# Two row chunks in turns at the start of a graph and expert network on eight cores

## The chip, the cores and the metric

The kernel runs on the 8 cores of one Trainium2 chip, as one program with other data on each core. The time is the device time of one execution, in microseconds, that of the slowest core. Before the change, three runs gave 577.80, 577.88 and 579.49 us; the median is 577.88 us.

## The reference, cut to what matters

N is 4096 nodes, D is 128 features, and `adj` is a sparse 4096 x 4096 matrix, used as dense:

```python
x = x + gnn0(layernorm(x), x2, adj, adj)     # the part that the change touches
x = x + ffn0(layernorm(x))                   # the upper half of the tokens by a router weight
x = x + sens(adj) @ (layernorm(x) @ W + B)   # sens: exp(-2 (1/r - 1)^2) where 0 <= r < 1
x = x + moe(layernorm(x))                    # 8 experts, the best 2 by a gate

def gnn0(x1, x2, G1, G2):                    # G1 = G2 = adj
    for b, xb in ((0, x1), (1, x2)):
        ax = G @ xb
        h = ax + (1 + eps[b]) * ax
        for i in range(3):
            h = relu(h @ W[b][i].T + bias[b][i])
        out[b] = h
    return concatenate(out) @ Wm.T + bm
```

## The kernel before, in words

Each core computes the whole first layer for all 4096 rows, since the router of the second layer ranks all tokens, and then the last two layers for its own 512 rows.

**Tiles and units.** The rows are cut into 8 chunks (c = 0 to 7) of 512, the sum over the 4096 columns into 32 tiles of 128. Two neighbouring tiles of `adj` are one load, `raw`, of 128 x 1024 fp32 (0.5 MB). A unit is such a pair for one chunk: (c, p) with p = 0 to 15. There are 128 units, in the order of n = 16 c + p. Fp32 products are made of three fp32r ones: ScalarE rounds `raw` to `ahi` (line 560), VectorE takes the rest `alo` (line 821), and the same is done with x (normalized, branch 0) and x2 (branch 1), which gives `xhi` and `xlo`. TensorE then does, for both branches and both tiles, three matmuls of 128 x 512 (lines 1219 to 1221, in `split3`): 12 a unit. A chunk sums into two PSUM banks, `MAIN[c]`: banks 6 and 7 for even chunks, 0 and 1 for odd ones.

**The x parts.** x and x2 are prepared in 8 groups of four tiles. VectorE takes statistics (lines 827, 830), GpSimd the scales (`x_scale`, lines 415 to 419), ScalarE the normalized x (line 550, four times) and the hi parts (lines 542, 553), GpSimd the lo parts (lines 424, 430). Unit (0, p) needs group p // 2 (line 1226). Later chunks find all groups made.

**Queues and order.** There are four `raw`, four `ahi` and four `alo` buffers. Each engine works through a list written out by hand. SyncE issues all DMAs (lines 324 to 359): the load of unit n waits until VectorE has finished unit n - 4 (`lo_ready`), `ahi` waits until TensorE has finished unit n - 4 (`unit_done`). Other work stands in these lists at fixed units of a chunk:

- SyncE: the parts of x and x2 in the first units, the small rows at n = 9, the weights `wp1` and `wp` at n = 10 (1.2 MB); from chunk 1 on loads and stores of `sens` at p = 4 to 6 and 2 to 4, loads of raw expert weights (`stage`, line 316) at p = 7, 8, 11, and stores of their parts at p = 10, 12, 14 (lines 319 to 322), which wait for GpSimd's `plo` (line 486).
- TensorE: the three layers of chunk c - 1 behind units p = 2, 5, 8 of chunk c (`layer`), the merge behind p = 11.
- ScalarE: the sums' hi parts at p = 2 (line 623), layer outputs at p = 6, 9, 12 (lines 629, 632). VectorE: the sums' lo parts at p = 3 (line 903), layer lo parts at p = 7, 10 (line 908), the residual at p = 15 (line 851), norm, state, router, statistics of the chunk at p = 2, 8, 9, 13 of the next chunk.
- GpSimd: after the x groups it waits for the weights and splits `upw` (lines 443, 445), subtracts for `gnnW` (447), waits for VectorE's scaling of the first layer (`w0_scaled`, lines 974 to 981, behind unit 12) and makes six `ghi` and six `glo` parts (451, 455). Then, for each chunk, it splits the expert weights `phi`, `plo` (484, 486), and takes the scale of the norm (`scale`, 459 to 461), which waits for VectorE's residual.

At the start TensorE does branch 1 of units 0 and 1, then branch 0 of both, then unit by unit.

Of the kernel before, what the change touches and what calls it, by code (L numbers as in the profile page):

```python
# [23 lines left out]
def build_program(nc, adj_tiles, x_in, x2_in, wpack_in, rows_in, moe_w1_in, moe_w2_in, sens_dram, parts_dram, out, cols, first_cols, rows):  # L24
# [5 lines left out]
    ALU = mybir.AluOpType  # L30
# [3 lines left out]
    P = 128  # L34
# [3 lines left out]
    CW = 512  # L38
# [4 lines left out]
    XG = [(0, 4), (4, 8), (8, 16), (16, 24), (24, 32)]  # L43
# [16 lines left out]
    LAYER_AT = (2, 5, 8)  # L60
    MERGED_AT = {c: (11 if c < NC - 1 else 10) for c in range(1, NC)}
# [11 lines left out]
    with ctx:  # L73
# [184 lines left out]
        hi_ready, lo_ready, unit_done = sem("hi_ready"), sem("lo_ready"), sem("unit_done")  # L258
        ghi_ready, glo_ready, mhi_ready, mlo_ready = sem("ghi_ready"), sem("glo_ready"), sem("mhi_ready"), sem("mlo_ready")
# [8 lines left out]
        ones_col = sem("ones_col")  # L268
# [20 lines left out]
        def _(sp):  # L289
# [33 lines left out]

            load_x(0)
            load_x2(0)
            for c in range(NC):
                for p in range(NU1):
                    n = c * NU1 + p
                    if n >= A1:

                        sp.wait_ge(lo_ready, n - (A1 - 1))
                    sp.dma_start(raw[n % A1][:, :], adj_tiles[n, :, :]).then_inc(adj_in[n % A1], 16)
                    if n == 1:
                        load_x(1)
                        load_x2(1)
                        load_x(2)
                    if n == 3:
                        load_x2(2)
                    if n == 4:
                        load_x(3)  # L340
                    if n == 5:
                        load_x2(3)
                    if n == 6:
                        load_x(4)
                    if n == 7:
                        load_x2(4)
                    if n == 9:
                        sp.dma_start(rw[:, :], rows_in[0, :].partition_broadcast(P)).then_inc(rw_in, 16)
                    if n == 10:
                        sp.dma_start(wp1[:, :], wpack_in[:, 0:first_cols]).then_inc(wp_in, 16)  # L350
                        sp.dma_start(wp[:, :], wpack_in[:, first_cols:]).then_inc(wp_in, 16)
                    if p in (2, 3, 4) and 2 <= c <= NS + 1:
                        store_sens(c - 2, p - 2)
                    if p in (4, 5, 6) and 1 <= c <= NS:
                        load_sens(c - 1, p - 4)
                    if c and p in PARTS_IN_AT and PARTS_IN_AT[p] < len(PARTS[c]):
                        load_raw_weights(PARTS[c][PARTS_IN_AT[p]])
                    if c and p in PARTS_OUT_AT and PARTS_OUT_AT[p] < len(PARTS[c]):
                        store_parts(PARTS[c][PARTS_OUT_AT[p]])
# [32 lines left out]
        def _(pool):  # L392
# [6 lines left out]
            own.do(pool.memset(ones16[:, :], 1.0))  # L399
# [33 lines left out]
            for i, groups in enumerate(((0,), (1,), (2, 3), (4, 5), (6, 7))):  # L433
                x_scale(i)
                for g in groups:
                    x2_low(g)
                    x1_low(g)
# [98 lines left out]
        def _(act):  # L536
# [18 lines left out]
            def hi(c, p):  # L555
                n = c * NU1 + p
                act.wait_ge(adj_in[n % A1], 16 * (n // A1 + 1))
                if n >= R1:
                    act.wait_ge(unit_done, n - (R1 - 1))
                act.activation(ahi[n % R1][:, :], raw[n % A1][:, :], ACT.Copy).then_inc(hi_ready, 1)  # L560

# [51 lines left out]
            def sums_high(c):  # L613

                for b in (1, 0):
                    if b:
                        act.wait_ge(ax1_done, c)
                    else:
                        act.wait_ge(unit_done, c * NU1)
# [14 lines left out]
            LOG_AT, RECIPROCAL_AT, LAYER_OUT_AT = {5: 0, 7: 1, 8: 2}, {10: 0, 11: 1, 13: 2}, {6: 0, 9: 1, 12: 2}  # L634

            def first_pass(c):
                for p in range(NU1):
                    hi(c, p)
                    if p == 0 and 2 <= c <= NS + 1:
                        sensitivity(c - 2, 2)  # L640
                    if p == 2:
                        sums_high(c)
                    if p in LAYER_OUT_AT:
                        layer_out(c, LAYER_OUT_AT[p])
# [7 lines left out]

            x2_high(0)
            hi(0, 0)
            hi(0, 1)
            x1_high(0)
            x2_high(1)
            hi(0, 2)
            x1_high(1)
            hi(0, 3)  # L660
            for g in range(2, NC):
                x2_high(g)
                x1_high(g)
                hi(0, 2 * g)
                hi(0, 2 * g + 1)
# [108 lines left out]
        def _(dve):  # L774
# [43 lines left out]
            def lo(c, p):  # L818
                n = c * NU1 + p
                dve.wait_ge(hi_ready, n + 1)  # L820
                dve.tensor_tensor(alo[n % R1][:, :], raw[n % A1][:, :], ahi[n % R1][:, :].bitcast(f32), ALU.subtract).then_inc(lo_ready, 1)  # L821

# [87 lines left out]
            MASK_AT, SQUARE_AT, LAYER_LOW_AT = {4: 0, 5: 1, 6: 2}, {11: 0, 12: 1, 14: 2}, {7: 1, 10: 2}  # L910

            def first_pass(c):
                for p in range(NU1):
                    lo(c, p)
                    if c > 1:
                        if p == 2:
                            norm_of(c - 1)
                        if p == 8:
                            state(c - 1)
                        if p == 9:  # L920
                            router(c - 1, x3[:, :, :])
                        if p == 13:
                            stats_before(c - 1)
                    if p == 3:
                        sums_low(c)
                    if p in LAYER_LOW_AT:
                        layer_low(c, LAYER_LOW_AT[p])
                    if p == 12:
                        with_bias(c)
                    if p == 5 and c == NC - 1:  # L930
                        with_bias(NC)
# [5 lines left out]
                    if p == (15 if c < NC - 1 else 13):  # L937
                        residual(c)
                        stats_of(c)
# [18 lines left out]

            own.do(dve.memset(cb[:, 0:1], TINY))
            own.do(dve.memset(cb[:, 1:2], -2.0))  # L960
            x_stats(0)
            lo(0, 0)
            lo(0, 1)
            x_stats(1)
            x_stats(2)
            for p in range(2, 5):
                lo(0, p)
            x_stats(3)
            lo(0, 5)
            lo(0, 6)  # L970
            x_stats(4)
            for p in range(7, 13):
                lo(0, p)
            dve.wait_ge(rw_in, 16)

            dve.tensor_scalar(scale12[:, :], R("eps"), 1.0, 1.0, ALU.add, ALU.add).then_inc(consts_v, 1)
            dve.wait_ge(consts_v, 1)
            dve.wait_ge(wp_in, 32)
            for b in range(2):

                dve.tensor_scalar(gnnw[b][0], gnnw[b][0], scale12[:, b:b + 1], None, ALU.mult).then_inc(w0_scaled, 1)
            for p in range(13, NU1):
                lo(0, p)
# [232 lines left out]
        def _(pe):  # L1216
# [6 lines left out]
            def branch1(c, p, b):  # L1223
                r = (c * NU1 + p) % R1
                if c == 0:
                    pe.wait_ge((x1lo_r, x2lo_r)[b], p // 2 + 1)
                for t in range(U1):
                    j = p * U1 + t
                    last = split3(MAIN[c][b][:, :], xhi[b][:, j, :], xlo[b][:, j, :],
# [4 lines left out]
            def main1(c, p):  # L1234
                pe.wait_ge(lo_ready, c * NU1 + p + 1)
                last = branch1(c, p, 1)
                if p == NU1 - 1:
                    last.then_inc(ax1_done, 1)
                branch1(c, p, 0).then_inc(unit_done, 1)
# [69 lines left out]
            for p in range(2):  # L1309
                pe.wait_ge(lo_ready, p + 1)  # L1310
                branch1(0, p, 1)
            for p in range(2):
                branch1(0, p, 0).then_inc(unit_done, 1)
            for p in range(2, NU1):
                main1(0, p)
            pe.wait_ge(wp_in, 32)
            pe.wait_ge(upw_ready, 2)
            pe.wait_ge(consts, 4 + CT)
            for c in range(1, NC):
                for p in range(NU1 if c < NC - 1 else NU1 - R1):  # L1320
                    main1(c, p)
                    if p in LAYER_AT:
                        layer(c, LAYER_AT.index(p), 1)
                        layer(c, LAYER_AT.index(p), 0)
                    if p == MERGED_AT[c]:
                        merge(c, (1, 0)).then_inc(merge_done, 1)

            for p in range(NU1 - R1, NU1):
                pe.wait_ge(lo_ready, ALL1 - NU1 + p + 1)
                last = branch1(NC - 1, p, 1)  # L1330
            last.then_inc(ax1_done, 1)
            turn(0)
            for p in range(NU1 - R1, NU1):
                branch1(NC - 1, p, 0).then_inc(unit_done, 1)
                if p < NU1 - 1:
                    last_layer(p - NU1 + R1, 1)
# [279 lines left out]
```

## Time and profile before

| | |
|---|---|
| runs, median | 577.88 us |
| the profiled execution, its own time | 580.41 us |
| its span on the slowest core (0), others from 570.9 | 578.7 us |
| TensorE busy | 548.6 us (95%) |
| VectorE busy | 420.3 us (73%) |
| ScalarE busy | 349.9 us (60%) |
| GpSimd busy | 174.6 us (30%) |
| DMA | 119.53 MB, mean 207 GB/s |

The span runs from the first to the last instruction of the core. Busy time is the union of an engine's instructions; matmuls are pipelined, so a matmul that lasts 0.39 us starts 0.23 us after the one before. The page also cuts the span into 40 slices of 14.5 us; TensorE's busy share in tenths reads 2788988999 and then 9 to the last slice but one, so what is not busy lies in the first ten slices.

### The profile page before, as it was taken

To read this page: it belongs to the slowest core of one execution; us is meant where nothing else is said; L and a number is where in the kernel's file an instruction comes from. 1 tells how busy PE (TensorE), PEld (TensorE's weight loads), DVE (VectorE), ACT (ScalarE), POOL (GpSimd) and SP (SyncE) were. 2 spreads that over 40 slices of the span, in tenths; PEclk is the share of its full clock that TensorE was granted. 3 is DMA by queue.
4 is the path that set the end of the run, shared out by engine and by line. 5 is a ranking of instruction groups with operands and counts; after the bars stand their busy time and mean duration, and the time that the engine had idled before them with its cause. 6 is when DMAs were issued, how large, how long until landed. Compare 5 with 4: busy or idle time off the path is not lost.

```text
span 578.7 us, 7130 instructions; the slowest of 8 cores (570.9 to 578.7 us)
## 1 busy us (share of the span) xinstructions
PE 548.6 (95%) x2461; PEld 438.5 (76%) x2461; DVE 420.3 (73%) x793; ACT 349.9 (60%) x513; POOL 174.6 (30%) x171
## 2 busy tenths in 40 slices
PE   2788988999999999999999999999999999999997
PEld 2577876888888788888878888888866666887785
DVE  4374866768967977886896667675659878938896
ACT  4667566558657765865676565445326766637663
POOL 4777923004001200400220050040202331306784
PEclk9989997999999999999999999999999999999999
DMA  8966799888789859988986986676049701930000
GB/s 242 321 209 204 210 321 211 247 282 271 255 245 342 246 191 302 257 266 264 310 262 206 293 264 216 202 236 201 2 136 319 271 1 33 273 132 1 2 1 18
DMA packets 36868, 119.53 MB, mean 207 GB/s; under 512 B 3936, under 2 KB 4704, under 8 KB 36704
## 3 DMA queue, kind: packets, MB, share of 16 engines
q1 hardware_dynamic: 36832, 119.08, 65.9%
q8 instruction: 19, 0.31, 0.2%
q14 instruction: 17, 0.14, 0.1%
HBM read 102.03 MB, written 17.04 MB: 206 GB/s over the span
## 4 chain that ended last, share of the span: by engine, by line
PE 68%; DVE 15%; ACT 5%; POOL 4%; DMA 3%; issue 2%; SPq 0%; ACTq 0%; DVEq 0%; POOLq 0%
PE bank L1219 20%; PE bank L1221 19%; PE bank L1220 19%; DMA raw<-adj_tiles_dram 3%; PE bank L1264 3%; DVE alo L821 2%; PE bank L1297 2%; ACT ahi L560 2%; ACT hT L550 2%; PE bank L1396 2%; DVE XU L1097 1%; DVE mparts L908 1%; POOL rs_y L417 1%; POOL xlo L430 1%; PE bank L1254 1%
## 5 line engine op out<-in xcount | busy, mean ns | idle before, releaser
L821 DVE TENSOR_TENSOR alo<-raw,ahi 128x1024 fp32r<-128x1024 f32 x128 | 170.1, 1333 | 111.9 <-ACT ahi L560 111.4
L1219 PE MATMUL bank<-ahi,xhi 128*128 128x512 f32 x512 | 204.5, 399 | 18.0 <-DVE alo L821 17.3
L560 ACT ACTIVATE ahi<-raw 128x1024 fp32r<-128x1024 f32 x128 | 135.0, 1059 | 131.9 <-PE bank L1221 105.3
L1220 PE MATMUL bank<-alo,xhi 128*128 128x512 f32 x512 | 201.6, 394 | 0.0
L1221 PE MATMUL bank<-ahi,xlo 128*128 128x512 f32 x512 | 201.5, 394 | 0.0
L1219 PEld LDWEIGHTS bank<-ahi,xhi 128*128 128x128 f32 x512 | 97.7, 191 | 40.7 <-DVE alo L821 18.6
L1220 PEld LDWEIGHTS bank<-alo,xhi 128*128 128x128 f32 x512 | 97.7, 191 | 20.8 <-issue 0.7
L1221 PEld LDWEIGHTS bank<-ahi,xlo 128*128 128x128 f32 x512 | 97.3, 190 | 21.0
L484 POOL TENSOR_TENSOR phi<-stage,cp 128x512 fp32r<-128x512 f32 x16 | 22.5, 1403 | 134.7 <-DMA stage<-moe_w_dram 134.7
L460 POOL TENSOR_SCALAR rs_v<-mv 128x4 f32<-128x4 f32 x7 | 2.5, 357 | 145.0 <-DVE mv L860 145.0
L532 POOL TENSOR_TENSOR hlo<-hfull,hhi 128x512 fp32r<-128x512 f32 (+1 forms) x24 | 31.5, 1343 | 12.4 <-ACT hhi L733 12.3
L1396 PE MATMUL bank<-wt,VM 128*128 128x256 f32 x128 | 28.6, 380 | 1.1 <-ACT VM L693 1.1
L1297 PE MATMUL bank<-hT,wp 128*128 128x512 f32 x64 | 29.5, 599 | 0.0
L908 DVE TENSOR_TENSOR mparts<-ms,mparts 128x512 fp32r<-128x512 f32 x28 | 28.8, 1068 | 0.0
L629 ACT ACTIVATE ms<-bank,wp 128x512 f32<-128x512 f32 x42 | 27.6, 674 | 1.8 <-PE bank L1221 1.8
L1396 PEld LDWEIGHTS bank<-wt,VM 128*128 128x128 f32 x128 | 23.9, 190 | 5.2 <-issue 2.1
L486 POOL TENSOR_TENSOR plo<-stage,phi 128x512 fp32r<-128x512 f32 x16 | 26.1, 1632 | 1.3
L467 POOL TENSOR_TENSOR zp<-zT,zp 128x512 fp32r<-128x512 f32 x8 | 11.2, 1394 | 43.2 <-ACT zp L587 43.2
L596 ACT ACTIVATE hT<-bank,wp 128x512 f32<-128x512 f32 x32 | 19.9, 712 | 3.5 <-PE bank L1221 3.5
L1219 PE MATMUL bank<-mparts,gparts 128*128 128x512 f32 x42 | 17.5, 417 | 4.0 <-DVE mparts L908 3.8
L550 ACT ACTIVATE hT<-XU,nmr,rs_y 128x128 f32<-128x128 f32 x32 | 13.2, 484 | 12.0 <-POOL nmr L419 12.0
L838 DVE SCALAR_TENSOR_TENSOR sens<-sens 128x1024 f32<-128x1024 f32 x16 | 19.5, 1219 | 0.0
(231 smaller groups left out, 809.2 us busy)
## 6 DMA issues: line engine op xcount, KB each, us to landing
raw<-adj_tiles_dram SPq DMA_DIRECT2D x128, 512.0 KB, 6.1
sens<-adj_tiles_dram SPq DMA_DIRECT2D x16, 512.0 KB, 8.8
sens_dram<-sens SPq DMA_DIRECT2D x16, 512.0 KB, 6.7
wt<-sens_dram SPq DMA_DIRECT2D x8, 1024.0 KB, 11.5
stage<-moe_w_dram SPq DMA_DIRECT2D x16, 256.0 KB, 9.1
parts_dram<-phi SPq DMA_DIRECT2D x16, 256.0 KB, 5.1
parts_dram<-plo SPq DMA_DIRECT2D x16, 256.0 KB, 6.1
w1hi<-parts_dram SPq DMA_DIRECT2D x4, 512.0 KB, 21.3
```

Of the source, the lines that this page charges most:

```text
L486: pool.tensor_tensor(lo, src, hi.bitcast(f32), ALU.subtract).then_inc(wlo_ready, 1)
L532: pool.tensor_tensor(hlo[e % 2][:, k, h], hfull[e % 2][:, k, h], hhi[e % 2][:, k, h].bitcast(f32), ALU.subtract).then_inc(hlo_ready, 1)
L550: act.activation(hT[:, g % 4, k * D:(k + 1) * D], XU[:, t, :], ACT.Identity, bias=nmr[:, t:t + 1], scale=rs_y[:, t:t + 1]).then_inc(x1n_r, 1)
L560: act.activation(ahi[n % R1][:, :], raw[n % A1][:, :], ACT.Copy).then_inc(hi_ready, 1)
L629: act.activation(ms[:, b, :], bank[2 + b][:, :], ACT.Relu, bias=wp[:, a:a + 1]).then_inc(m_ready, 1)
L821: dve.tensor_tensor(alo[n % R1][:, :], raw[n % A1][:, :], ahi[n % R1][:, :].bitcast(f32), ALU.subtract).then_inc(lo_ready, 1)
L908: dve.tensor_tensor(mlo[b], ms[:, b, :], mhi[b].bitcast(f32), ALU.subtract).then_inc(mlo_ready, 1)
L1219: pe.matmul(dst, whi, mhi, start=start, stop=False)
L1220: pe.matmul(dst, whi, mlo, start=False, stop=False)
L1221: return pe.matmul(dst, wlo, mhi, start=False, stop=stop)
L1297: pe.matmul(down_bank(f)[:, :], wp1[:, a:a + D], hidden(f)[:, k, :], start=k == 0, stop=k == HB - 1).then_inc(down_done, 1)
L1396: last = pe.matmul(bank[(2, 0)[h]][:, HALF[h]], VM[:, i * CT + t, :], wt[i][:, t, HALF[h]], start=i == 0 and t == 0, stop=i == NC - 1 and ...
```

## The change

Let place n be the position in the new order of units, `ORDER`. Places 0 to 15 alternate between chunks 0 and 1: (0,0), (1,0), (0,1), (1,1) and so on to (1,7). Places 16 to 23 are the rest of chunk 0, 24 to 31 the rest of chunk 1; from 32 on the order is as before. Chunk 0 is complete behind place 23 (before: 15), chunk 1 behind 31 as before. Group g of x is needed from place 4 g on for g < 4, and from 16 + 2 (g - 4) for the others.

- The work of a finished chunk hangs on `BASE`: 24 for chunk 0's layers (before: 16), 35 for chunk 1's (before: 32), as before for the rest. Layers of chunk 0 stand behind places 26, 29, 32, of chunk 1 behind 37, 40, 43; the residuals are at 39 and 50 (before 31, 47), with the norm 3, the state 9, the router 10 and the statistics 14 places on. The `sens` work, the `stage` loads and the stores of expert parts stay at their places 16 c + p.
- x and x2 come in six loads each (before five) at places up to 13; x2's first part is issued ahead of x's. The rows are loaded at 15 (before 9), `wp1` and `wp` at 18 (before 10). VectorE scales the first layer behind place 22 (before: 12). The two last groups of x are made on ScalarE behind places 16 and 18.
- The first two pairs are loaded, split and used in halves of 128 x 512.
- Ahead of its first tile TensorE does 18 matmuls of 128 x 512 on a bf16 tile of ones, into a bank that is not read. VectorE sets these ones (before: GpSimd).
- TensorE's waits for the weights and constants stand behind place 24, the one for `upw` behind the loop.

```diff
-    XG = [(0, 4), (4, 8), (8, 16), (16, 24), (24, 32)]
+    XG = [(0, 4), (4, 8), (8, 12), (12, 16), (16, 24), (24, 32)]
-    LAYER_AT = (2, 5, 8)
-    MERGED_AT = {c: (11 if c < NC - 1 else 10) for c in range(1, NC)}
+    FRONT = NU1 // 2
+    ORDER = [(n % 2, n // 2) for n in range(2 * FRONT)] + [(c, p) for c in range(2) for p in range(FRONT, NU1)]
+    ORDER += [(c, p) for c in range(2, NC) for p in range(NU1)]
+    HEAD = 2
+    HALVED = 2
+    WARM = 18
+    ENDS = {c + 1: ORDER.index((c, NU1 - 1)) + 1 for c in range(NC)}
+    BASE = {c: {1: ENDS[1], 2: ENDS[2] + 3}.get(c, NU1 * c) for c in range(1, NC)}
+    LAYERS = {BASE[c] + p: (c, i) for c in range(1, NC) for i, p in enumerate((2, 5, 8))}
+    MERGES = {BASE[c] + (11 if c < NC - 1 else 10): c for c in range(1, NC)}
...
+            X_AT, X2_AT = {1: 1, 3: 2, 5: 3, 8: 4, 12: 5}, {3: 1, 4: 2, 6: 3, 9: 4, 13: 5}
...
+                    tile = ORDER[n][0] * NU1 + ORDER[n][1]
+                    if n < HALVED:
+                        sp.dma_start(raw[n][:, 0:CW], adj_tiles[tile, :, 0:CW]).then_inc(half_in[n], 16)
+                        sp.dma_start(raw[n][:, CW:], adj_tiles[tile, :, CW:]).then_inc(adj_in[n], 16)
+                    else:
+                        sp.dma_start(raw[n % A1][:, :], adj_tiles[tile, :, :]).then_inc(adj_in[n % A1], 16)
...
-                    if n == 9:
+                    if n == 15:
                         sp.dma_start(rw[:, :], rows_in[0, :].partition_broadcast(P)).then_inc(rw_in, 16)
-                    if n == 10:
+                    if n == 18:
                         sp.dma_start(wp1[:, :], wpack_in[:, 0:first_cols]).then_inc(wp_in, 16)
...
-            for i, groups in enumerate(((0,), (1,), (2, 3), (4, 5), (6, 7))):
+            x2_low(0)
+            for i, groups in enumerate(((0,), (1,), (2,), (3,), (4, 5), (6, 7))):
...
+            X2_HIGH_AT, X1_HIGH_AT = {2: 1, 4: 2, 8: 3, 11: 4, 13: 5}, {1: 0, 3: 1, 6: 2, 9: 3, 12: 4, 14: 5}
+            LATE_HIGH_AT = {16: 6, 18: 7}
...
+                    if n == NU1 + 6:
+                        scale_first_layer()
...
+            pe.wait_ge(ones16_set, 1)
+            for _ in range(WARM):
+                pe.matmul(bank[TURN][:, :], ones16[:, :], ones16[:, :].unsqueeze(1).to_broadcast([P, CT, P]), start=True, stop=True)
+            for n in range(HEAD):
+                branch1(n, 1)
+            for n in range(HEAD):
+                branch1(n, 0).then_inc(unit_done, 1)
+            for n in range(HEAD, ALL1 - R1):
+                main1(n)
+                if n == ENDS[1]:
+                    pe.wait_ge(wp_in, 32)
+                    pe.wait_ge(consts, 4 + CT)
+                if n in LAYERS:
+                    layer(*LAYERS[n], 1)
+                    layer(*LAYERS[n], 0)
```

## Rows read from the trace of the kernel before

**Rows 1.** The cores: span and granted clock of the profiled execution's slowest core.
```profile
core 0: 578.7 us, clock 0.991
```

**Rows 2.** Stretches: busy us (instructions) by engine, TensorE's granted clock, DMA share, GB/s.
```profile
0.00:110.00 110.00, 88.18 (x350) 70.12 (x351) 65.97 (x112) 67.94 (x99) 62.13 (x76) 0.95 0.82 245
110.00:440.00 330.00, 329.41 (x1501) 270.13 (x1500) 244.83 (x344) 198.21 (x228) 54.87 (x44) 1.00 0.76 239
12.00:30.00 18.00, 13.26 (x48) 10.11 (x47) 8.33 (x32) 11.74 (x22) 12.56 (x14) 1.00 0.95 315
30.00:33.40 3.40, 3.40 (x9) 2.68 (x9) 3.37 (x16) 3.37 (x7) 2.42 (x2) 0.50 0.51 167
88.80:95.00 6.20, 6.08 (x14) 4.34 (x15) 3.99 (x4) 2.92 (x5) 1.17 (x1) 0.51 0.99 183
```

**Rows 3.** Waits of TensorE, 0 to 110 us: total, times, longest.
```profile
PE bank L1219 <- DVE alo L821: 17.3, 4, 10.5
PE bank L1219 <- DVE mparts L908: 3.8, 1, 3.8
```

**Rows 4.** Timeline to 90 us: start, duration, engine, line, instruction, idle before and its releaser.
```profile
4.80 0.63 ACT L542 ACTIVATE xhi<-VM 128x512 fp32r<-128x512 f32 x1 [2.72 <-DMA VM<-x_dram]
8.17 1.06 ACT L560 ACTIVATE ahi<-raw 128x1024 fp32r<-128x1024 f32 x1 [2.73 <-DMA raw<-adj_tiles_dram]
9.26 1.23 DVE L821 TENSOR_TENSOR alo<-raw,ahi 128x1024 fp32r<-128x1024 f32 x1 [4.03 <-ACT ahi L560]
9.83 1.06 ACT L560 ACTIVATE ahi<-raw 128x1024 fp32r<-128x1024 f32 x1 [0.60 <-DMA raw<-adj_tiles_dram]
10.54 0.79 PE L1219 MATMUL bank<-ahi,xhi 128*128 128x512 f32 x1 [10.54 <-DVE alo L821]
13.24 1.30 POOL L430 TENSOR_TENSOR xlo<-hT,xhi 128x512 fp32r<-128x512 f32 x1 [4.75 <-ACT xhi L553]
15.82 0.63 PE L1219 MATMUL bank<-ahi,xhi 128*128 128x512 f32 x1
...
29.50 0.50 PE L1219 MATMUL bank<-ahi,xhi 128*128 128x512 f32 x1 [4.04 <-DVE alo L821]
...
79.72 0.39 PE L1220 MATMUL bank<-alo,xhi 128*128 128x512 f32 x1
...
84.70 0.39 PE L1221 MATMUL bank<-ahi,xlo 128*128 128x512 f32 x1
```

**Rows 5.** Groups by line, 0 to 110 us: count, busy us, mean ns, idle before.
```profile
L560 ACT ACTIVATE ahi<-raw 128x1024 fp32r<-128x1024 f32 x31 | 32.0, 1052 | 23.8 <-DMA raw<-adj_tiles_dram 17.0 <-PE bank L1221 6.8
L550 ACT ACTIVATE hT<-XU,nmr,rs_y 128x128 f32<-128x128 f32 x32 | 13.2, 484 | 12.0 <-POOL nmr L419 12.0
L430 POOL TENSOR_TENSOR xlo<-hT,xhi 128x512 fp32r<-128x512 f32 x8 | 11.6, 1452 | 11.6 <-ACT xhi L553 11.6
L451 POOL TENSOR_TENSOR gparts<-wp,cp 128x128 fp32r<-128x128 f32 x6 | 5.1, 890 | 0.0
L484 POOL TENSOR_TENSOR phi<-stage,cp 128x512 fp32r<-128x512 f32 x3 | 4.2, 1397 | 16.4 <-DMA stage<-moe_w_dram 16.4
L455 POOL TENSOR_TENSOR gparts<-wp,gparts 128x128 fp32r<-128x128 f32 x6 | 2.6, 474 | 0.1
L981 DVE TENSOR_SCALAR wp<-wp,scale 128x128 f32<-128x128 f32 x2 | 1.4, 755 | 0.0
```

**Rows 6.** VectorE's and SyncE's timeline from 59 us, and SyncE's waits, 110 to 150 us.
```profile
59.23 8.80 DVE L821 TENSOR_TENSOR alo<-raw,ahi 128x1024 fp32r<-128x1024 f32 x5 [0.41 <-ACT ahi L560]
86.34 0.33 SPq L321 DMA_DIRECT2D parts_dram<-phi  x1
87.42 0.33 SPq L332 DMA_DIRECT2D raw<-adj_tiles_dram  x1
SPq L321 <- POOL plo L486: 7.2, 2, 6.4
```

**Rows 7.** The stage tile from 60 to 110 us: issue to landing.
```profile
DMA to landing us min/median/max: 8.0/10.1/12.3
```

More of the change, by code:

```diff
@@ L651, in first_pass @@
                             sensitivity(c - 1, p - 14)
+            X2_HIGH_AT, X1_HIGH_AT = {2: 1, 4: 2, 8: 3, 11: 4, 13: 5}, {1: 0, 3: 1, 6: 2, 9: 3, 12: 4, 14: 5}
+            LATE_HIGH_AT = {16: 6, 18: 7}
             x2_high(0)
[L654 to L665, printed above, removed]
+            for n in range(NU1):
+                if n < HALVED:
+                    hi_halves(n)
+                else:
+                    hi(n)
+                if n in X2_HIGH_AT:
+                    x2_high(X2_HIGH_AT[n])
+                if n in X1_HIGH_AT:
+                    x1_high(X1_HIGH_AT[n])
             for c in range(1, NC):
@@ L912, in first_pass @@
+            RESIDUAL_AT = {BASE[c] + (15 if c < NC - 1 else 13): c for c in range(1, NC)}
+            NORM_AT = {BASE[c] + 18: c for c in range(1, NC - 1)}
+            STATE_AT = {BASE[c] + 24: c for c in range(1, NC - 1)}
+            ROUTER_AT = {BASE[c] + 25: c for c in range(1, NC - 1)}
+            STATS_AT = {BASE[c] + 29: c for c in range(1, NC - 1)}
             def first_pass(c):
                 for p in range(NU1):
[L914 to L931, printed above, removed]
+                    n = c * NU1 + p
+                    lo(n)
+                    if n in NORM_AT:
+                        norm_of(NORM_AT[n])
+                    if n in STATE_AT:
+                        state(STATE_AT[n])
@@ L932, in first_pass @@
+                    if n in ROUTER_AT:
+                        router(ROUTER_AT[n], x3[:, :, :])
+                    if n in STATS_AT:
+                        stats_before(STATS_AT[n])
+                    if n in SUMS_LOW_AT:
+                        sums_low(SUMS_LOW_AT[n])
+                    if n in LAYER_LOW_AT:
+                        layer_low(*LAYER_LOW_AT[n])
+                    if n in BIAS_AT:
+                        with_bias(BIAS_AT[n])
                     if c <= NS:
@@ L1221, in split3, with branch1 @@
                 return pe.matmul(dst, wlo, mhi, start=False, stop=stop)
[L1223 to L1224 removed]
+            def branch1(n, b):
+                c, p = ORDER[n]
+                r = n % R1
+                if n < HALVED and b:
+                    pe.wait_ge(half_lo, n + 1)
                 if c == 0:
```

157 lines of the change are left out of this document (74 added, 83 removed).

## The prediction, on record before the change was run

> **What bounds the kernel now.** I read the cores first: the eight spans of one execution lie between 570.9 and 578.7 us, and the time is that of the slowest, core 0 [rows 1]. Then the stretches: of the 549 us in which TensorE is busy, nearly all lie end to end; from 110 to 440 us it is idle for 0.6 of 330 us, but in the first 110 us it is busy for 88.2, so 21.8 us are idle there [rows 2]. The waits of that stretch name the idle time: four waits for alo tiles, 17.3 us, and one of 3.8 us for the mparts of a layer [rows 3]. The timeline adds the clock: the first 13 matmuls, from 10.54 to 15.82 us, start 0.44 us apart, and the last 23 before 84.9 us 0.227 apart (4.98 us by 22) [rows 4]; the granted clock is 0.50 from 30 to 33.4 us and 0.51 from 88.8 to 95 us, each time right behind an idle stretch of about 4 us [rows 2, 4]. At the slow pace the first 13 matmuls lose 13 x 0.21 = 2.7 us, the second stretch half of 3.4 = 1.7, the third half of 6.1 = 3.0. So a TensorE that was fed at full clock from time zero would end at 578.7 - 21.8 - 2.7 - 1.7 - 3.0 = 549.5 us. Call this the body; everything below is what is added to it. The change adds no TensorE work behind the first tile.
>
> A unit (pair of tiles, both branches) is 12 matmuls: 12 x 0.227 = 2.73 us. In the first row chunk each pair of units needs a new group of x (hi and lo parts of four tiles for both branches): one per 5.5 us. On ScalarE a group costs two copies of 0.63 and 4 x 0.41 for the norm, 2.9 us, and its two ahi 2.1 us more; on GpSimd the two lo parts cost 2.9 us, and the scales come on top [rows 4, 5]. That is 5 us or so on either engine, in turns that wait for each other, and the 4.0 us gap before 29.50 us [rows 4] is that chain.
>
> **The alternation.** With chunks 0 and 1 taking turns, a group of x lasts four units, 10.9 us, against 7.1 us of ScalarE (2.9 + 4 x 1.05) and about 5 of GpSimd. Groups 4 to 7 must serve two units each at places 16 to 23, but are made at places 11 to 18, ahead of time. The other supplier is the DMA. It moved 315 GB/s from 12 to 30 us, with the queues full [rows 2], so a tile pair of 0.524 MB takes 1.66 us. Up to place 18 it has to bring 19 pairs and both x, 14.2 MB: 45 us at that rate, while TensorE gets there no earlier than 58 us (below). So I cost the supply of the first 24 places at nothing; it is hidden by the 13 us between these.
>
> The Trainium skill's page "HBM Reference", section Specifications, says that the two cores of a pair share a domain and get about 358 GB/s each. The row above shows 315, below it. By 358 the 45 us would be 40, by the row they are 45; both are hidden.
>
> **The start.** Before, the first part of x2 lands at 4.80 us, the first pair at 8.17, the second at 9.83; the first matmul starts at 10.54 [rows 4]. In halves, the first 0.26 MB should be there at about half of the 3.4 us between VM and the first pair, 6.5 to 7 us. A half then takes 0.6 on ScalarE and 0.65 on VectorE (half of 1.06 and 1.23, with some fixed part) [rows 4], so the first matmul can start at 7.7 to 8.3. The 18 constant matmuls start near 1.2 us, cost 18 x 0.44 = 7.9 us if all are slow and less if the clock rises on the way, so they end by 8 to 9.1 and lie beside the DMA. But the 12 matmuls of branch 1 (2.73 us) run out of work at about 11.6, and branch 0 needs the xlo of x. That chain is ScalarE free behind the four halves, about 10.1 (second pair 9.5 to 9.8, 0.6 for its last half), then 4 x 0.41 + 0.63 + gaps, GpSimd 1.30: 14.0 us, where it was 13.24 + 1.30 = 14.54 [rows 4]. So TensorE has done 2.73 us of work at 14.0: an effective start of 11.3 us. Before it was 10.54 + 2.7 = 13.2. Bounds: 10.6 (second pair lands earlier) to 13 (the clock falls again in the 2.4 us pause). Unit 2 starts at 11.3 + 5.5 = 16.8 and place n ends at 11.3 + 2.73 (n + 1). The swapped loads of x and x2 cost nothing: x lands a slot later, about 0.9 us, and its scales are due only at 10.1.
>
> Place 21 thus ends at 71.4. Before it ended at 84.93, the last matmul of the group being issued at 84.70 [rows 4], and one layer (6 matmuls, 1.4 us) lay before it: the new order is ahead by 84.93 - 1.4 - 71.4 = 12.1 us here. Before, 3.8 + 3.0 us were lost right behind this place. So the question is what is late next.
>
> **What is moved behind it.** The layers of chunk 0 go from places 18, 21, 24 to 26, 29, 32, and the weights pack is loaded at 18 instead of 10; the scaling of the first layer moves on VectorE from place 12 to 22, while GpSimd's list keeps its order: upw, gnnW, then the six ghi and six glo that wait for the scaling, and only then the expert weights. Their store stays on the SyncE queue at place 26, ahead of the loads 27 and later. In steady state tile n may be split on VectorE when unit n - 4 is done, plus 1.05 + 1.23 + 0.3. With T18 the end of place 18:
> - VectorE splits tile 22 at T18 + 2.6, masks (1.2, the shape of a split), scales (0.2 + 2 x 0.75) [rows 5]: T18 + 5.6.
> - GpSimd does the twelve parts. They took 5.1 and 2.6 us, 7.7 in all; at the mean of one glo (0.47) twelve would take 5.7. I take 6.8: VectorE was in five splits back to back then (8.80 us for five where one takes 1.23) and is less dense here. Then phi takes 1.4 and plo, the same shape, as much and a gap, 2.9 [rows 5, 6]: T18 + 15.4.
> - SyncE issues the store, then load 27: 1.1 us more as from 86.34 to 87.42 [rows 6]: T18 + 16.5. Before, load 27 was issued at 87.42, 2.5 us behind place 21; here it is T21 + 8.3. The first pair, behind two small loads, landed at 8.17, some 6.4 us after its issue; with 1.05 MB in the queue at 315 GB/s and some 2 us of latency it is 5.3, which I take; ahi, alo and the first sums_low, half a split, are 1.05 + 1.4 + 0.7: alo 27 and mparts at T18 + 25.0.
> - TensorE is through unit 26 at T18 + 8 x 2.73 = T18 + 21.8 and wants these mparts for the first layer: a stall of 3.2 us, bounds 0 and 7.
> - Load 31 stands behind the store of the third part at place 30, whose stage load (place 27) is itself only issued at T18 + 16.7; stage loads landed 8.0 to 12.3 us after issue [rows 7]. At 8: 24.7, two steps of GpSimd 27.6, load issued 28.7, landed 34, split 36.4, layer part 37.1. TensorE asks at 25.0 + 1.4 + 3 x 2.73 = 34.6: a stall of 2.5 us, bounds 0 and 6.
> - At place 42 the store of part 3 now waits for scale(1), which waits for the residual at place 39; SyncE stood 6.4 us at this line before, past 110 us, without TensorE feeling it [rows 2, 6]. I count 1 us, bounds 0 and 4.
> - A stall of 3.8 brought half clock for 6.1 us; one near 3 may or may not. I take 0.7 us, a fifth of 3.4.
>
> The Trainium skill's "GPSIMD Engine Reference", section Specifications, says that GpSimd shares its SBUF interfaces with VectorE and is slowed by VectorE instructions with two SBUF inputs, which the alo split is. The rows show it: 0.89 us for one ghi beside five dense splits, 0.47 for a glo behind them. If it held for every part, the twelve would take 10.7 and the first stall be 7; if for none, 5.7 and 2.
>
> The other steps (residual, norm, router of chunks 1 and 2 a few places on) keep their cost; VectorE is busy for 245 of 330 us from 110 to 440 [rows 2], and this cover hides them; bunched around place 50 they could cost 1 to 2 us.
>
> **Sum.** 549.5 + 11.3 + 3.2 + 2.5 + 1 + 0.7 = 568.2 us span. The profiled execution took 580.41 us at a span of 578.7: 1.7 more, 569.9; the median of the runs, 577.88, is 2.5 below that execution: 567.4, I say 568. Own range 563 to 573.
>
> **Rivals.**
> - A, the queue holds nothing up: the twelve parts and the store finish while loads 23 to 26 last. For it: SyncE's 6.4 us wait was free. Against it: the stall at 84.7 us came at this very kind of place. 549.5 + 11.3 + 0.5 = 561.3 span, 560.5 as a median.
> - B, the supply limits the front after all: 315 GB/s was with large packets only; with parts and weights in the queue 183 GB/s at share 0.99 are seen at 88.8 to 95 [rows 2]. If the pairs 18 to 27 with 1.2 MB of weights and 1.6 MB of sens, 8.5 MB, go at 220, they take 39 us for 27 of work, of which some 5 are not covered, 5 more than in the forecast: 573.
> - C, slower than before: SyncE's queue falls behind GpSimd's list and all three layers of chunk 0 stall as the one at 84.7 did, 3.8 + 3.0 + some 0.4 for the repeated ramp, 7.2 each: 549.5 + 11.3 + 21.6 = 582.4 span, 581.6. It decides from 19 us of loss behind place 21 on.
> - D, the change does not do what it says at the start: the constant matmuls do not raise the clock or it falls in the pauses: 13.2 instead of 11.3, 570.
>
> **Chances.** Forecast 0.48, A 0.27, B 0.12, C 0.04, D 0.05, and 0.04 for a loss in between that leaves no difference. Without change means within 0.3%, 576.1 to 579.6, about what this measurement can tell. Faster 0.92, same 0.04, slower 0.04. The range, with half of A and all of B: 559 to 575.
>
> **What would show it.** In the new profile: TensorE's first matmuls on constants near 1.2 us, the first tile near 8, a pause to about 14; then no wait on alo up to place 26; place 21 ending near 71; SyncE waiting for plo 8 us or more before the store at place 26, load 27 issued some 8 us behind place 21; a TensorE wait for mparts of about 3 us near 85 and another near 98. If the latter are missing, A is right; if ScalarE waits for raw while SyncE does not wait for plo, B.

## The result, and the profile after

The changed kernel takes 584.04 us (median of 5 runs, 583.35 to 585.29) against 577.88 before: a ratio of 1.0095, 95% interval 1.0077 to 1.0113. It is slower, by 5 to 6 us. (The two profiled executions lie closer together, 582.0 against 578.7 us of span, since the one before took 2.5 us more than its median; the books below explain those 3.3 us.) The forecast was 568 us and, with 92 in 100, faster. The slowest core (2) has a span of 582.0 us; the others lie between 573.4 and 581.1, so as before it is several cores that are late, not one. Some executions of each kernel here run in a slower state; every time and ratio given is of the others alone.

First the slices of the page (tenths of 40 slices), which answer to 2788988999 for TensorE before:

```profile
span 582.0 us, 7176 instructions; the slowest of 8 cores (573.4 to 582.0 us)
PE   6999893899999999999999999999999999999997
...
PEclk9899997899999999999999999999999999999999
```

The front is full, as the alternation promised: slices 2 to 5 read 9998 where they read 7889. But the seventh slice (87 to 102 us) reads 3, and the clock dips there. The five longest waits of TensorE over the whole span (total, times, longest) name it; they answer to [rows 3]:

```profile
PE bank L1246 <- DVE mparts L925: 8.9, 1, 8.9
PE bank L1246 <- DVE mparts L930: 3.4, 3, 1.9
PE bank L1246 <- DVE alo L841: 3.2, 1, 3.2
PE bank L1246 <- POOL xlo L435: 1.8, 1, 1.8
PE bank L1246 <- DVE alo L837: 1.5, 1, 1.5
```

L925 is VectorE's lo part of chunk 0's sums: the first layer, behind place 26. On the eight cores this one wait is 6.1 to 9.8 us. The stretches (as in [rows 2]) say what the clock does behind it:

```profile
15.70:19.20 3.50, 3.50 (x10) 2.72 (x9) 0.85 (x2) 1.77 (x3) 3.26 (x5) 0.51 0.93 346
94.20:104.50 10.30, 5.51 (x13) 4.38 (x14) 6.79 (x7) 4.44 (x5) 3.18 (x2) 0.50 0.90 279
114.70:118.20 3.50, 3.50 (x10) 2.69 (x9) 1.52 (x2) 3.08 (x5) 0.00 (x0) 0.51 0.74 274
0.00:110.00 110.00, 93.44 (x379) 72.74 (x380) 61.79 (x111) 64.76 (x95) 67.46 (x79) 0.94 0.80 248
110.00:440.00 330.00, 326.04 (x1478) 266.75 (x1477) 238.32 (x336) 198.41 (x231) 53.56 (x43) 0.99 0.73 236
```

The books close with the same body as before. Idle up to 110 us: 16.6; the constant matmuls, which are busy but bring nothing: 6.2; idle from 110 to 440: 4.0; half clock: 3.5/2 + 5.5/2 + 3.5/2 = 6.3. Together 33.1, and 582.0 - 33.1 = 548.9. The kernel before gives the same by the same sum: 29.2 lost up to 110 us and 0.6 idle behind leave 578.7 - 29.8 = 548.9. So nothing but these losses differs: the front got shorter, and more than that was lost from place 26 on.

Why the layer waits is read in SyncE's and GpSimd's timelines (start, duration, engine, line, instruction, idle before), which answer to [rows 5, 6]. SyncE of the changed kernel, with its waits for `plo` over the whole span (total, times, longest) below:

```profile
72.71 2.60 SPq L348 DMA_DIRECT2D raw<-adj_tiles_dram  x2
...
87.98 0.33 SPq L331 DMA_DIRECT2D parts_dram<-phi  x1
...
88.83 0.46 SPq L348 DMA_DIRECT2D raw<-adj_tiles_dram  x1
```

```profile
SPq L331 <- POOL plo L493: 40.8, 8, 12.7
```

GpSimd, VectorE and ScalarE, which it waits for or which wait for it, from the same execution:

```profile
64.53 1.30 POOL L435 TENSOR_TENSOR xlo<-hT,xhi 128x512 fp32r<-128x512 f32 x1
...
65.80 1.03 POOL L450 TENSOR_TENSOR upw<-wp,cp 128x512 fp32r<-128x512 f32 x1
...
76.20 0.48 DVE L1000 TENSOR_SCALAR wp<-wp,scale 128x128 f32<-128x128 f32 x2
...
76.76 4.22 POOL L458 TENSOR_TENSOR gparts<-wp,cp 128x128 fp32r<-128x128 f32 x6 [6.30 <-DVE wp L1000]
...
81.06 4.53 POOL L462 TENSOR_TENSOR gparts<-wp,gparts 128x128 fp32r<-128x128 f32 x6
...
85.56 1.03 POOL L491 TENSOR_TENSOR phi<-stage,cp 128x512 fp32r<-128x512 f32 x1
...
95.93 1.06 ACT L566 ACTIVATE ahi<-raw 128x1024 fp32r<-128x1024 f32 x1 [11.61 <-DMA raw<-adj_tiles_dram]
...
98.99 0.76 PE L1246 MATMUL bank<-mparts,gparts 128*128 128x512 f32 x1 [8.92 <-DVE mparts L925]
```

Read it backwards. TensorE's layer starts at 98.99; tile 27 reached ScalarE at 95.93; its load was issued at 88.83, behind the store of 87.98, for which SyncE had stood still for 12.7 us since load 26; the store needed GpSimd's first split (85.56), behind the twelve parts (76.76), behind VectorE's scaling (76.20). ScalarE's row names a DMA, but up to 88.83 the load had not been issued; it then took 7.1 us, where the median of these loads is 5.9. On the eight cores SyncE stood here for 12.4 to 12.7 us.

### The profile page after: what moved, and what is told of

The parts are those of the page before. It is cut to its first block, busy times and chain, and to the rows that moved or that the text cites. A ratio compares the mean times of both kernels' runs of the same rounds, so it can differ in the third digit from the quotient of the medians.

```text
span 582.0 us, 7176 instructions; the slowest of 8 cores (573.4 to 582.0 us)
## 1 busy us (share of the span) xinstructions
PE 553.9 (95%) x2479; PEld 439.8 (76%) x2479; DVE 412.3 (71%) x796; ACT 349.2 (60%) x515; POOL 180.1 (31%) x174
## 4 chain that ended last, share of the span: by engine, by line
PE 59%; DVE 19%; DMA 7%; POOL 5%; ACT 4%; issue 3%; SPq 2%; DVEq 0%; ACTq 0%; POOLq 0%
PE bank L1246 17%; PE bank L1248 16%; PE bank L1247 16%; DMA raw<-adj_tiles_dram 5%; DVE alo L837 4%; PE bank L1296 2%; PE bank L1329 2%; DMA VM<-x_dram 2%; PE bank L1428 2%; ACT ahi L566 2%; DVE mparts L930 2%; DVE XU L1124 1%; DVE sens L860 1%; ACT hT L557 1%; DVE hfull L1169 1%
## 5 line engine op out<-in xcount | busy, mean ns | idle before, releaser
L837 DVE TENSOR_TENSOR alo<-raw,ahi 128x1024 fp32r<-128x1024 f32 x126 | 166.1, 1325 | 118.4 <-ACT ahi L566 118.1
L566 ACT ACTIVATE ahi<-raw 128x1024 fp32r<-128x1024 f32 x126 | 132.7, 1057 | 129.8 <-PE bank L1248 101.9
L491 POOL TENSOR_TENSOR phi<-stage,cp 128x512 fp32r<-128x512 f32 x16 | 21.1, 1319 | 95.8 <-DMA stage<-moe_w_dram 95.8
L930 DVE TENSOR_TENSOR mparts<-ms,mparts 128x512 fp32r<-128x512 f32 x28 | 24.9, 929 | 0.0
L474 POOL TENSOR_TENSOR zp<-zT,zp 128x512 fp32r<-128x512 f32 x8 | 11.1, 1384 | 43.2 <-ACT zp L599 43.2
L608 ACT ACTIVATE hT<-bank,wp 128x512 f32<-128x512 f32 x32 | 19.9, 710 | 3.5 <-PE bank L1248 3.5
L1246 PEld LDWEIGHTS bank<-mparts,gparts 128*128 128x128 f32 x42 | 8.1, 193 | 17.1 <-issue 9.3
```

Of the source, the lines that this page charges most:

```text
L930: dve.tensor_tensor(mlo[b], ms[:, b, :], mhi[b].bitcast(f32), ALU.subtract).then_inc(mlo_ready, 1)
L1246: pe.matmul(dst, whi, mhi, start=start, stop=False)
```

## The experiments

All ratios are to the kernel before, measured beside it on the same chip. Its median was 577.88 to 580.78 us on these chips, so experiments made on different chips are compared by ratio.

**1. Take the stores out of chunk 1.** Each entry of PARTS is one load, split and store of expert weights.

```diff
-    PARTS = {1: (0, 1, 2), 2: (3, 4), 3: (5, 6), 4: (7, 8), 5: (9, 10), 6: (11, 12, 13), 7: (14, 15)}
+    PARTS = {1: (), 2: (0, 1, 2), 3: (3, 4, 5), 4: (6, 7), 5: (8, 9, 10), 6: (11, 12, 13), 7: (14, 15)}
```

> The changed kernel with nothing of the expert weights in chunk 1's places: PARTS gives chunk 1 none and chunks 2, 3 and 5 three each; the same 16 loads, splits and stores are done. Queue theory (SyncE stands at the store of place 26 until GpSimd has made the twelve parts and the first split, so load 27 comes late and the first layer stalls): the wait of the first layer's matmul for mparts L925, 8.9 us on the slowest core, falls below 2, the half clock behind it goes, SyncE's longest wait for plo (12.7) goes; 582 - 8.9 - 2.7 - some 2 of the next waits: time 569 to 573. Rival, supply theory (ScalarE fell behind at the x groups and the raw tiles come late anyway, the store is only the last to be late): load 27 is issued earlier but ScalarE still waits for raw, the stall stays above 5, time 579 to 583. Second rival: the same stall turns up in chunk 2, whose store at place 42 now has the first split in front of it: 577 to 581.

575.63 us, ratio 0.9940 (0.9916 to 0.9965): 1.5% below the changed kernel, and faster than before. The wait on L925 is gone on all eight cores; the waits of the slowest core (1) up to 200 us:

```profile
PE bank L1246 <- DVE alo L841: 3.4, 2, 2.0
PE bank L1246 <- DVE mparts L930: 2.8, 1, 2.8
PE bank L1246 <- DVE alo L837: 2.3, 2, 1.9
```

Core 3 has, in the same view:

```profile
PE bank L1246 <- DVE mparts L930: 5.9, 2, 5.1
```

The first expectation holds for place 26, and the second rival in part: on five cores a wait of 2.6 to 5.3 us on mparts L930 ends at 149 to 151 us, in chunk 2. There SyncE stood 10.8 us at the store of place 42 (9.2 on core 5) and once more at that of place 46: 5.8 to 7.2 us on the five cores where TensorE waited, 4.2 and 4.3 on two of those where it did not. The changed kernel has only two parts in this chunk. It stood at place 42 for 9.4 to 11.1 us, hardly again behind it, and on none of its cores did TensorE wait for mparts between 120 and 160 us. So the long stand was free there by itself; what goes with the waits here is the second one. Experiment 7 takes that on. The time missed the 569 to 573 that I gave the queue theory alone.

**2. The same edit to the kernel before.**

> The kernel before the change, with the same new PARTS as in e1 (no expert weights in chunk 1's places). There the 3.8 us stall at 84.7 us came with a raw tile that took 12.4 us to land, behind weights, sens and stage loads; two of five extra loads go. Both theories: little, 574 to 578. If it gains as much as e1 gains over the changed kernel (over 8 us), the store is a burden of either order and not what the change made late.

580.0 us, ratio 1.0003 (0.9970 to 1.0036). The stores at these places cost the old order nothing; it is the change that made them late.

**3. Load and scale the layer weights early.** Rows at place 9, weights at 10, scaling behind place 12, as before the change.

> The changed kernel with the rows loaded at place 9, the weights at 10 and the first layer's scaling on VectorE behind place 12, as before the change; all else as changed. Queue theory: GpSimd does not wait 6.3 us for the scaling any more, the twelve parts end near 80 instead of 85.6, load 27 is issued about 6 us earlier, the stall of 8.9 falls to 2 to 4 and the half clock shortens: 575 to 579. Supply theory: 1.2 MB of weights at place 10 delay the raw tiles of places 11 to 16 by up to 3.8 us and the x groups with them; a new wait for alo in the front eats what is won: 582 to 586.

587.61 us, ratio 1.0136 (1.0083 to 1.0189), slower than the changed kernel. The side of the supply theory came: TensorE waited 7.3 us in all on the slowest core (6) for alo tiles of line 837 (changed kernel: 1.5). The time lies above even its 582 to 586. The queue theory's 575 to 579 missed, for its first step did not happen: GpSimd reached the twelve parts late even without waiting for the scaling, and the first layer waited 7.8 us (3.9 to 7.3 on the others) instead of 2 to 4:

```profile
72.52 2.02 POOL L450 TENSOR_TENSOR upw<-wp,cp 128x512 fp32r<-128x512 f32 x1
...
78.13 8.08 POOL L458 TENSOR_TENSOR gparts<-wp,cp 128x128 fp32r<-128x128 f32 x6
...
86.29 4.51 POOL L462 TENSOR_TENSOR gparts<-wp,gparts 128x128 fp32r<-128x128 f32 x6
...
93.18 0.33 SPq L331 DMA_DIRECT2D parts_dram<-phi  x1
```

The x groups end late on GpSimd, at 72.5 us instead of 65.8, and the twelve parts take 12.6 us beside dense VectorE splits. So moving the loads back does not free the queue: with the front delayed as it is here, GpSimd's list itself ends too late for place 26.

**4. Reorder GpSimd only.** Splits 0 and 1 ahead of the twelve parts; PARTS as in the change.

```diff
+            for i in (0, 1):
+                split_weights(i)
             pool.wait_ge(w0_scaled, 2)
...
                 for i in PARTS[c]:
-                    split_weights(i)
+                    if i > 1:
+                        split_weights(i)
```

> The changed kernel with its own PARTS, only GpSimd's list reordered: the splits of expert weights 0 and 1 ahead of the twelve parts of the layer weights instead of behind them. GpSimd stood idle for 6.3 us there, waiting for the scaling. Queue theory: the store of place 26 goes out near 80 instead of 88 us, the first layer's wait of 8.9 us falls below 3; the twelve parts end near 90, just when the first layer wants them: 572 to 578. Rival 1, the late part is the stage load (place 23, landing 8 to 12 us later): the splits wait for it, hold the twelve parts back, and the first layer now waits for GpSimd's gparts: 580 to 585. Rival 2, supply: unchanged, 584.

579.57 us, ratio 0.9971 (0.9954 to 0.9988), just outside the span I gave the queue theory, 1.2% below the changed kernel. No transfer and no amount of work was changed. On its slowest core (0) the store of place 26 left at 81.28 instead of 87.98; the first layer's wait is down to 0.61 (0.4 to 3.0 on the eight cores, on five of them now for GpSimd's parts of the layer weights, as rival 1 had it), and the second layer waits instead, 1.4 to 5.2 us (timeline of core 0, TensorE and SyncE):

```profile
93.41 0.50 PE L1249 MATMUL bank<-mparts,gparts 128*128 128x512 f32 x1 [0.61 <-POOL gparts L474]
...
97.61 0.33 SPq L331 DMA_DIRECT2D parts_dram<-phi  x1
...
108.48 0.80 PE L1249 MATMUL bank<-mparts,gparts 128*128 128x512 f32 x1 [5.24 <-DVE mparts L933]
```

It is the store of place 30 now, whose split stands behind the twelve parts.

**5. Give the front its lead back.** GpSimd's scales of the last x load ahead of group 5, alone on the changed kernel:

```diff
-            for i, groups in enumerate(((0,), (1,), (2,), (3,), (4, 5), (6, 7))):
+            for i, groups in enumerate(((0,), (1,), (2,), (3,), (4,), (5, 6, 7))):
-            X_STATS_AT = {1: 1, 3: 2, 6: 3, 8: 4, 13: 5}
+            X_STATS_AT = {1: 1, 3: 2, 6: 3, 8: 4, 12: 5}
```

> The changed kernel with its own PARTS and only the edit of e6: the scales of the last x load ahead of group 5 on GpSimd, their statistics at place 12 on VectorE. This gives ScalarE and the loads their lead back before place 17, but leaves the store of place 26 behind GpSimd's twelve parts. Queue theory: GpSimd reaches the twelve parts no earlier than VectorE's scaling at place 22, so the store goes out at most 3 us earlier and the first layer still waits 5 to 9 us: ratio to before 1.003 to 1.009. Supply theory (the lost lead was the cause): the wait falls below 3, ratio 0.985 to 0.995.

582.8 us, ratio 1.0038 (1.0010 to 1.0067). The queue theory's range; on the slowest core (3) the wait is as long as ever, and it is 6.3 to 9.4 us on the eight cores:

```profile
PE bank L1246 <- DVE mparts L925: 9.0, 1, 9.0
```

and in its timeline VectorE's scaling of the layer weights comes when it did in the changed kernel (76.20; on the other seven cores it comes at 72.7 to 75.0):

```profile
76.32 0.48 DVE L1000 TENSOR_SCALAR wp<-wp,scale 128x128 f32<-128x128 f32 x2
```

The lost lead costs something (0.6% here, 1.0038 against 1.0095), but it is not what makes the first layer late.

**6. The same with the queue free** (experiment 1 and this edit).

> e1 (expert weights out of chunk 1) with GpSimd's scales of the last x load moved from behind group 5 to ahead of it, and VectorE's statistics for them from place 13 to 12. In the changed kernel ScalarE waited 4.4 us for these scales in front of the ahi of place 17, TensorE 1.5 to 1.9 us at 60 to 62 us, and the loads behind it left late. If this is what is left of the front: ScalarE's longest wait for nmr falls below 2, the wait for alo near 60 goes with the half clock that some cores have there: 2 to 4 us less than e1, 571 to 574. Rival (the lead is made up again later): as e1, 575 to 577.

573.2 us, ratio 0.9867 (0.9827 to 0.9907). ScalarE's longest wait for nmr went from 4.4 to 2.8 us, not below 2 as expected, and the waits for alo between 55 and 70 us from 1.9 to 0.5 or less. It is 0.7% below experiment 1, and the intervals do not overlap (0.9827 to 0.9907 against 0.9916 to 0.9965), so this loss comes on top of the other.

**7. Free the queue in chunk 2 too**: experiment 1, with GpSimd's first split of chunk 2 ahead of the norm's scale.

```diff
+            ahead = PARTS[2][0]
             for c in range(1, NC):
                 for i in PARTS[c]:
-                    split_weights(i)
+                    if i != ahead:
+                        split_weights(i)
+                if c == 1:
+                    split_weights(ahead)
                 scale(c)
```

> e1 with GpSimd's first weight split of chunk 2 put ahead of the scale of chunk 1's norm. In e1 SyncE stood 10.8 us at the store of place 42, since GpSimd did the scale (it waits for the residual at place 39) first; on four cores TensorE then waited 2.6 to 5.1 us for mparts near 140 us, with half clock for 3.4 to 6.8. Queue theory: SyncE's wait falls below 6, the TensorE wait goes, the slowest core gains 3 to 6: 570 to 573. Rival (the raw tiles there are late by the queues being full, not by the wait): as e1.

571.22 us, ratio 0.9832 (0.9803 to 0.9861), 1.1% below experiment 1. SyncE's longest wait for plo behind 110 us falls from 10.8 to 5.2, and the TensorE wait that ended near 149 us goes: the longest on mparts is 0.7 on any core. SyncE's waits from 110 to 200 us, on the slowest core of experiment 1 and then of this one:

```profile
SPq L331 <- POOL plo L493: 23.5, 4, 10.8
```

```profile
SPq L331 <- POOL plo L493: 22.5, 6, 5.2
```

The sum hardly changes, the longest does. Three stands of at most 5.4 us are covered by the tiles in flight; 10.8 us and then some 6 more were not on five cores, though 10.8 alone was in the changed kernel, as 6.4 was before [rows 6]. So no single length divides free from costly here. That a second stand counts when the loads have not yet caught up from the first is my reading; no run tests it by itself.

**8. All three.**

> The changed kernel with the three edits of e1, e6 and e7 together (no expert weights in chunk 1, scales of the last x load ahead of group 5, first split of chunk 2 ahead of the norm's scale). If the two later edits take away different waits, their gains over e1 (0.7% and 1.1%) add up: ratio to before 0.975 to 0.98, 564 to 569 us by a before of 580. If both only free the same slowest cores' lead, the better one stands alone: 0.983.

567.52 us, ratio 0.9788 (0.9770 to 0.9807), as expected if the gains add up: 2.1% less than before the change and 3.0% less than the changed kernel. The cores' spans lie between 562.9 and 567.2 us.

**9. The start.** Four experiments. Without the constant matmuls:

> The changed kernel without the 18 constant matmuls (WARM 0; bank TURN is not read before it is written again, so nothing of the result is left out). With them the first tile came at 10.52 us at full clock, then TensorE paused from 13.4 to 15.4 for xlo and ran at half clock from 15.7 to 19.2 us. If they are worth what I forecast, the first 12 matmuls at half clock cost 2.5 us: 586. If the pause eats them (12 matmuls at 0.44 end at 15.8, when xlo is there anyway, and the clock then rises once instead of rising, falling and rising), no loss or a gain of up to 2: 582 to 584.

585.11 us, ratio 1.0092 (1.0067 to 1.0117), where the changed kernel has 1.0095: no effect. Without the halves:

> The changed kernel with the first two pairs loaded, split and used whole (HALVED 0); the rest as changed. In the changed kernel the first half landed only at 9.1 us, as late as a whole pair before (8.2), and all four halves by about 10; the first tile began at 10.5. Theory now: the loads in the queue share the engines, so halves bring nothing, and the start hangs on the xlo of x: same time as the changed kernel, 583 to 585. If the halves do work as I forecast them, the first tile comes 1 to 2 us later and the time is 585 to 586.

584.22 us, ratio 1.0064 (1.0038 to 1.0090): no loss; whether a small gain can't be told, the interval overlapping that of the change. Without both, on experiment 8:

> e8 without the constant matmuls and without the halves: the alternation and the moved work alone. From e4 and e5, each without effect on the changed kernel: same as e8 within 0.3%. If the two are needed together (whole pairs at half clock), up to 3 us more, as my forecast had them.

567.14 us, ratio 0.9793 (0.9769 to 0.9818): same as experiment 8. And with fewer loads beside the first pair:

> e8 with one wait more on SyncE: it issues the loads from place 2 on only when the first pair has landed. Theory: loads in the queue share the engines, so the first half landed at 8.1 to 9.1 us because eleven others were under way; with six behind it, it lands at 7 to 7.5 and the first tile starts near 8.5 instead of 10 to 10.5, xlo of x 1 us earlier: 1 us less than e8. Rival: the DMA starts late anyway (74 to 99 GB/s from 4 to 6 us) and the later pairs now come late: 0 to 3 us more than e8.

568.33 us, ratio 0.9797 (0.9776 to 0.9818), same as experiment 8. On its eight cores the first half came at 7.55 to 9.36 us, in experiment 8, without the gate, at 7.62 to 8.84, and in the changed kernel at 7.80 to 9.11. So my theory of the shared queue is not shown.

The timeline of the changed kernel's first 16 us (it answers to [rows 4]) shows what the two edits run into:

```profile
1.12 6.20 PE L1343 MATMUL bank<-ones 128*128 128x512 bf16 x18 [1.12 <-DVE ones L989]
...
9.11 0.63 ACT L570 ACTIVATE ahi<-raw 128x512 fp32r<-128x512 f32 x1 [4.76 <-DMA raw<-adj_tiles_dram]
...
10.52 0.50 PE L1246 MATMUL bank<-ahi,xhi 128*128 128x512 f32 x1 [3.20 <-DVE alo L841]
...
11.59 1.64 ACT L557 ACTIVATE hT<-XU,nmr,rs_y 128x128 f32<-128x128 f32 x4
...
15.37 0.50 PE L1246 MATMUL bank<-ahi,xhi 128*128 128x512 f32 x1 [1.79 <-POOL xlo L435]
```

The first tile starts at 10.52, as before (on the other cores at 9.2 to 10.0, where it was 10.3 to 10.8). The clock is up, the 12 matmuls of branch 1 are done in 2.7 us, and then TensorE waits for the xlo of x until 15.37; from 15.7 us the clock is at half for 3.5 us (the stretch above), on this core and on three of the other seven. Without constants (the experiment without them, its slowest core) the first eight of the same 12 run 0.43 us apart and the rest at the full pace; they end at the same wait, 0.8 us long, at 15.29, and between 14 and 20 us the clock falls on none of the cores:

```profile
10.01 0.76 PE L1246 MATMUL bank<-ahi,xhi 128*128 128x512 f32 x1 [10.01 <-DVE alo L841]
...
15.29 0.50 PE L1246 MATMUL bank<-ahi,xhi 128*128 128x512 f32 x1 [0.79 <-POOL xlo L435]
```

On these two cores branch 0 starts within 0.1 us of the same time either way: it waits for the xlo of x, which neither edit makes earlier.

## Why the prediction was wrong

**The front: right in kind, half in size.** I had place 21 end at 71.4 us. On the slowest core the matmul ahead of the stalled layer was issued at 89.68, so place 26 ended at 89.9 and place 21 at 89.9 - 13.65 = 76.3; the order is ahead by 84.93 - 1.4 - 76.3 = 7.2 us, not 12.1. The missing 4.9 are the start (below; 1.4), 1.5 us of waiting for alo at 62 us, and 1.7 us of the half clock in the first pause, which stood in my text only as a bound. The supply by DMA cost TensorE nothing up to place 16, as forecast. That 4.4 us of ScalarE waiting for the scales of x (four tiles more in one group than at the start, 4.2 us on GpSimd) would hold up the ahi of place 17 I had not seen: the list has an order, and I had only compared sums of busy time.

**The start: wrong.** I had halved the 3.4 us between x2's part and the first pair, and let the first half land at 6.5 to 7. It landed at 9.11 on the slowest core and at 7.80 to 8.57 on the others, where the whole pair landed at 7.97 to 8.38 before. Effective start 15.37 - 2.7 = 12.7 us instead of 11.3, the old one being 13.2. With the half clock behind the pause, 1.7 us more, the start of this core is worse than before, not better. Rival D, with 5 in 100, was the case at this step: the constants did raise the clock, and it fell in the pause.

**The queue behind place 26: the right mechanism, its stall too small by 5.7 us.** This is the step that failed in size and, with the front, in sign: 3.2 us of stall and 0.7 of half clock were forecast, 8.9 and 2.8 measured. Three of its terms were too small. With T18, the end of place 18, at 89.9 - 21.8 = 68.1:

| step, as time behind T18 | forecast | measured |
|---|---|---|
| scaling done on VectorE | 5.6 | 8.6 |
| twelve parts on GpSimd, duration | 6.8 | 8.8 |
| first split done | 15.4 | 19.9 |
| load 27 issued | 16.5 | 20.7 |
| load 27 in use on ScalarE | 21.8 | 27.8 |
| first layer starts | 25.0 | 30.9 |
| wait of TensorE | 3.2 | 8.9 |

3.0 us come from the assumption that VectorE splits tile 22 at T18 + 2.6; it did so at 73.74, T18 + 5.6. That ScalarE's lost lead is the reason is not shown: experiment 5 gives the lead back, and the wait is as long. What both traces show is tiles that come late: ScalarE waited 2.2 us for tile 21 in the changed kernel, 7.0 us from issue to use, and in experiment 5 2.5 us for tile 21 and 1.1 for tile 22, 8.6 and 9.5 us from issue to use. I had costed the supply of the first 24 places at nothing; whether it is the reason no run tests. 2.0 come from the twelve parts, where I took a value below the old 7.7 since VectorE would be less dense: in the change the second six took 4.53 us where they had taken 2.6 [rows 5]. 1.8 us come from the landing, 7.1 instead of 5.3. The other steps of the chain came within 0.6 us. A stall that stands at the end of a chain takes the sum of its errors: my bound of 7 us was exceeded on five of the eight cores. And with 8.9 us of idling the half clock behind it cost 2.8 us, not 0.7.

**The following places.** Second layer: a wait of 1.95 us and 1.8 of half clock, third layer: none, against 2.5 forecast. Place 42: 1 us forecast, none measured, though SyncE stood there for 10.8 us. It came to cost 2.6 to 5.3 us on five cores only in experiment 1, which put a third part into the chunk. Behind that 2.0 us are idle in small waits up to 440 us (before: 0.6), which I had not forecast.

**The sum.** Forecast loss 18.7 us on the body, measured 33.1: start and first clock dip +3.1, the wait at 62 us +1.5, first layer with its clock +7.7, the rest some +2. Rival C (slower than before through this very queue) had the mechanism and a 4 in 100 chance; it wanted 19 us of loss behind place 21, reckoned from a lead of 12. From the lead of 7.2 that there was, 14 suffice, and some 17.4 were lost: 8.9 + 2.8 at the first layer, 4.0 of waits behind 110 us and 1.8 of half clock.

**GpSimd beside VectorE.** The second six parts took 4.53 us beside splits of VectorE and 2.57 before, with fewer beside them; in experiment 3, beside splits and masks without a gap, the first six took 8.08 us instead of 4.22. This agrees with what the Trainium skill's "GPSIMD Engine Reference" says in its section Specifications, that GpSimd's SBUF interfaces are shared with VectorE, with contention from VectorE instructions that have two SBUF inputs. I had named it, and then taken the middle of the range.

## What to carry to other kernels

When an issue queue is filled in program order, every store in it that waits for a slow engine is a gate for all loads behind it; after reordering the work, follow that gate's whole chain and compare it with the tiles in flight. Here 9 to 11 us at place 42 were free by themselves, 10.8 and some 6 soon behind it cost up to 5.3 us, and 12.4 to 12.7 at place 26 cost 6.1 to 9.8. When a reorder buys lead in one place, look at what was tuned to the old places: here moving three small items (the expert weights by one chunk, one group of scales, one split) turned 0.9% slower into 2.1% faster. A chain of five estimated steps ahead of a stall needs a range that is the sum of theirs, and its upper end belongs in the chances.

## What the runs showed that I had not expected

- A half of a pair (0.26 MB) lands hardly sooner than the whole did: 7.80 to 9.11 us against 7.97 to 8.38 on the eight cores, with more loads in the queue behind it. Holding those loads back did not clearly help (7.55 to 9.36 us against 7.62 to 8.84), so the cause of the landing times stays open.
- Raising the clock early was worth nothing here: on four cores it fell again near 15 us. On the slowest one TensorE had been idle for 3.2 us behind the constants, worked for 2.8 and waited 1.8 before that. Without the constants, TensorE had more work at the slow pace and a shorter wait, and the clock did not fall.
- The twelve small parts on GpSimd took 7.7, 8.8 and 12.6 us in three kernels, the more the denser VectorE's work beside them.
- SyncE stood for 9.4 to 11.1 us at one store of the changed kernel, and TensorE did not feel it on any core.
